# Mixture of experts in three parts of the tokens, and layer norms with a buffer for every tile

## The chip, the cores and the metric

One core of a Trainium2 chip runs the whole network as one program. The metric is the device time of one execution in microseconds (us); lower is better. Engines: PE (TensorE, matmuls and transposes), DVE (VectorE), ACT (ScalarE), POOL (GpSimd), SP (SyncE, which issues most DMAs).

## What is computed

Eight layers on x of 8 x 512 tokens with 128 channels, each `x = x + f(layernorm(x))`: a WKV attention, a mixture of experts, a landmark attention, the same mixture of experts again, a hyperbolic attention, a gated feed-forward, a causal attention, the gated feed-forward again. The change touches the mixtures of experts and the eight layer norms:

```python
def _layernorm(x, axis=-1, eps=1e-05):
    m = jnp.mean(x, axis=axis, keepdims=True)
    v = jnp.var(x, axis=axis, keepdims=True)
    return (x - m) / jnp.sqrt(v + eps)
...
gate_scores = jax.nn.softmax(jnp.einsum('btc,ce->bte', x, Wg) + bg, axis=-1)
h = jax.nn.relu(jnp.einsum('btc,ech->bteh', x, W1) + b1)
expert_out = jnp.einsum('bteh,ehc->btec', h, W2) + b2
topk_scores, topk_idx = jax.lax.top_k(gate_scores, TOP_K)
top_probs = jax.nn.softmax(topk_scores, axis=-1)
sel = jnp.take_along_axis(expert_out, topk_idx[..., None], axis=2)
out = jnp.sum(sel * top_probs[..., None], axis=2)
```

There are 8 experts with 512 hidden units, and each token uses two of them.

## The kernel before

The 4096 tokens are 32 tiles of 128 (`TILES`), a token in each partition. X holds them token by token in SBUF, XT turned round, channel by channel. A list of stages in `program` (L2766) runs a layer norm and then a layer, eight times; everything is unrolled, and each engine has its own program, tied to the others by semaphores.

**Layer norm** (L126). DVE takes the statistics, ACT the root, and then the tokens are scaled and turned: DVE scales six tiles of each pair of batches (L184), ACT two (L214), PE turns them (L198), ACT copies them from PSUM to XT (L218). The scaled tiles stand in `xn`, which has room for one pair of batches (eight tiles), so DVE and ACT wait for PE's `turned` (L181, L211) before they write over it. Ahead of the experts (layers 1 and 3) the layer norm is given `kept`, with room for all 32 tiles, since the experts read it afterwards; there these waits are absent.

**Experts** (L429). The tokens are split in two halves (`SIDES = 2`, 16 tiles each). For each half the rows (token, expert) are sorted by expert into a list in DRAM, `sent`: with 2 x 16 tiles of rows and up to a tile of padding for each expert, a half has 40 rooms of 128 rows (`ROOM`), and each room belongs to one expert (`owners`). The order of the work:

- PE and DVE work out gates, ranks, places (`place`) and owners (L521 to L683). PE's ranking matmuls are at L532 and L536, DVE's steps on the counts at L652 to L676. PE and ACT then turn the gate weights (L543, L609).
- POOL scatters the normed rows to `sent`: two indirect DMAs per token tile, first half and then second half, 64 in all (L508).
- SP loads four rooms at a time (a "quad", L490), three buffers deep. The first quad of a half waits for all 32 scatters of that half (L487). SP's queue is in order: two loads, then for each quad the load of the quad after next and the store of its results (L498).
- PE turns the quad's rows (L551); DVE copies them from PSUM (`take`, L695). For each room DVE copies the expert's first weights (`fetch`, L689, three buffers), PE multiplies (`up`, L562), ACT applies bias and relu (L617), and PE multiplies by the second weights (`down`, L572), two rooms behind `up`. `turn_rows` of the next quad stands ahead of the `up` of a quad's third room. After a quad's last `down` PE waits for its own matmuls (L576) and DVE copies the results out (`give`, L701).
- Between the two halves PE adds the second bias, weighted by the gates, for all eight batches (L584), DVE into X (L708).
- POOL gathers each half's results back by token once all stores of that half have landed, 32 indirect DMAs per half (L515), and at the end DVE adds them to X by quarters of the tokens, 16 operations each (L728, L731), each quarter when its gathers have landed (`gathered`, L725).

DVE's order around `take`, which the prediction speaks of:

```python
for q in range(ALL):
    for m in range(q * 4 + 3, min(q * 4 + 7, ALL * 4)):
        fetch(m)
        if m % 4 == 1 and q + 1 < ALL:
            take(q + 1)
    give(q)
```

`load_experts` (L413) sets the experts' weights and `xn` up for layers 0 to 3, and fills both lists `sent` once with rows of x, from SP beside the first layer norm, so that padding rooms hold numbers.

Of the kernel before, what the change touches and what calls it, by code (L numbers as in the profile page):

```python
# [125 lines left out]
def layernorm(nc, stage, X, XT, K, loads=(), arrived=None, kept=None):  # L126


    with ExitStack() as ctx:
# [5 lines left out]
        xn = s.sb("xn", [P, 2, QT, C]) if kept is None else None  # L135
        normal = lambda i, k, j: xn[:, k, j, :] if kept is None else kept[:, (i * 2 + k) * QT + j, :]
# [20 lines left out]
        def _(dve):  # L157
# [20 lines left out]
            for i in range(B // 2):  # L178
                for k in range(2):
                    if kept is None:  # L180
                        dve.wait_ge(turned[k], i + 1)  # L181
                    for j in range(DVE_TILES[k]):
                        t = bass.ds(i * (2 * QT) + (k * QT + j), 1)
                        ins = nc.vector.tensor_scalar(normal(i, k, j), flat(X[:, t, :]), rstd[:, t], shift[:, t], ALU.mult, ALU.add)  # L184
                    ins.then_inc(xn_ready, 1)

        @block.tensor
        def _(pe):
            for k in range(2):
                pe.sem_inc(turned[k], 1)  # L190
            for i in range(B // 2):
                for k in range(2):
                    pe.wait_ge(xn_ready, i * 2 + (k + 1))
                    pe.wait_ge(copied[k], i + 1)
                    for j in range(QT):
                        if k == 1 and j == DVE_TILES[1]:
                            pe.wait_ge(act_xn_ready, i + 1)
                        ins = nc.tensor.transpose(turned_ps[:, k, j * P:(j + 1) * P], normal(i, k, j), K["ident"])  # L198
                    ins.then_inc(turned[k], 1)

        @block.scalar
        def _(act):
# [6 lines left out]
            for i in range(B // 2):  # L209
                if kept is None:  # L210
                    act.wait_ge(turned[1], i + 1)  # L211
                for j in range(DVE_TILES[1], QT):
                    t = bass.ds(i * (2 * QT) + (QT + j), 1)
                    ins = nc.scalar.activation(normal(i, 1, j), flat(X[:, t, :]), ACT.Identity, bias=shift[:, t], scale=rstd[:, t])  # L214
                ins.then_inc(act_xn_ready, 1)
                for k in range(2):
                    act.wait_ge(turned[k], i + 2)
# [195 lines left out]
def load_experts(nc, s, D, sent):  # L413
# [10 lines left out]
    parts += [(rows[n:n + P * (TILES + 8) // 2], D["x"][0:P * (TILES + 8) // 2]) for rows in sent for n in range(0, P * (TILES + 8), P * (TILES + 8) // 2)]  # L424
# [4 lines left out]
def experts(nc, stage, X, XT, K, W, sent, returned, turn):  # L429

    with ExitStack() as ctx:
        s = Store(nc, ctx, stage)
        E = EXPERTS
        SIDES = 2
        MINE = TILES // SIDES
        QUADS = MINE * 2 // 4 + 2
        ROOM = QUADS * 4
        ALL = SIDES * QUADS
# [25 lines left out]
        rows_sent, rows_back = 16 * 2 * MINE, 16 * TILES // SIDES  # L464
# [18 lines left out]
        def _(sp):  # L483

            def load(q):
                if q % QUADS == 0:
                    sp.wait_ge(scattered[q // QUADS], rows_sent * (turn + 1))  # L487
                if q >= BUFS:
                    sp.wait_ge(turned, q - BUFS + 1)
                sp.dma_start(xs[:, q % BUFS], sent[q // QUADS][q % QUADS * 4 * P:(q % QUADS + 1) * 4 * P].rearrange("(n p) c -> p n c", p=P)).then_inc(xs_loaded[q % BUFS], 16)  # L490
# [3 lines left out]
            for q in range(ALL):  # L494
# [3 lines left out]
                sp.dma_start(returned[q // QUADS][q % QUADS * 4 * P:(q % QUADS + 1) * 4 * P].rearrange("(n p) c -> p n c", p=P), ys[:, q % BUFS]).then_inc(ys_stored[q % BUFS], 16)  # L498

        @block.gpsimd  # L500
        def _(pool):
            pool.wait_ge(W["loaded"], W["loads"])
            pool.wait_ge(place_ready, 1)
            for side in range(SIDES):
                for t in range(side * MINE, (side + 1) * MINE):
# [3 lines left out]
            for side in range(SIDES):  # L509
                for k in range(BUFS):  # L510
                    pool.wait_ge(ys_stored[k], 16 * len([q for q in range((side + 1) * QUADS) if q % BUFS == k]))
                for t in range(side * MINE, (side + 1) * MINE):
# [5 lines left out]
        def _(pe):  # L518
# [11 lines left out]
            for side in range(SIDES):  # L530
                for k in range(2):
                    nc.tensor.matmul(y_ps[:, 0].rearrange("p a b -> p (a b)")[:, side * 2 * P:(side + 1) * 2 * P], counts[:, side * 2 + k], K["precedes"][:, k * 2 * P:(k + 1) * 2 * P],  # L532
                                     start=False, stop=(k == 1 and side == 1))
            for side in range(SIDES):
                for k in range(2):
                    ins = nc.tensor.matmul(t_ps[:, 1, side * E:(side + 1) * E], counts[:, side * 2 + k], K["same_expert"], start=(k == 0 and side == 0), stop=(k == 1 and side == 1))  # L536
# [9 lines left out]
            def turn_rows(q):  # L546
# [3 lines left out]
                for k in range(4):  # L550
# [3 lines left out]
            def up(n):  # L554
                q, k = divmod(n, 4)
# [9 lines left out]
            def down(n):  # L565
                q, k = divmod(n, 4)
                e = pe.value_load(owners[0:1, n:n + 1], min_val=0, max_val=E - 1)
# [7 lines left out]
                if k == 3:  # L575
# [13 lines left out]
            for n in range(ALL * 4 + 2):  # L589
                if n < ALL * 4:  # L590
                    if n % 4 == 2 and n // 4 + 1 < ALL:
                        turn_rows(n // 4 + 1)
                    up(n)
                if n >= 2:
                    down(n - 2)
                    if n - 2 == QUADS * 4 - 1:
# [4 lines left out]
        def _(act):  # L601
# [9 lines left out]
            for n in range(ALL * 4):  # L611
                e = act.value_load(owners[0:1, n:n + 1], min_val=0, max_val=E - 1)
# [8 lines left out]
        def _(dve):  # L621
# [42 lines left out]
            for side in range(SIDES):  # L664
                mine = slice(side * 2 * MINE, (side + 1) * 2 * MINE)
                ins = nc.vector.tensor_tensor(flat_ranks[:, mine], positions[:, mine], first[:, side, None, :].to_broadcast([P, 2 * MINE, E]), ALU.add)
# [4 lines left out]
            for side in range(SIDES):  # L671
                ins = nc.vector.tensor_tensor(begun[:, side], base[:, side, None, :].to_broadcast([P, ROOM, E]), K["rooms"][:, :, None].to_broadcast([P, ROOM, E]), ALU.is_le)
# [12 lines left out]
            def fetch(n):  # L685
                e = dve.value_load(owners[0:1, n:n + 1], min_val=0, max_val=E - 1)
# [4 lines left out]
            def take(q):  # L691
                dve.wait_ge(turned, q + 1)
                if q >= 2:
                    dve.wait_ge(h_raw, (q - 1) * 4)
                nc.vector.tensor_copy(xt[:, q % 2].rearrange("c a b -> c (a b)"), t_ps[:, q % 2]).then_inc(xt_ready, 1)  # L695

            def give(q):
# [3 lines left out]
                nc.vector.tensor_copy(ys[:, q % BUFS], y_ps[:, order["quad", q] % 2]).then_inc(y_copied, 1)  # L701

            def add_bias(i):
                if i % (B // SIDES) == 0:
                    dve.wait_ge(scattered[i // (B // SIDES)], rows_sent * (turn + 1))
# [18 lines left out]
            for k in range(2 * SIDES):  # L724
                dve.wait_ge(gathered[k], rows_back * (turn + 1))  # L725
# [2016 lines left out]
def program(nc, D, out, saved, sent, returned, at, width):  # L2742
# [3 lines left out]
    with ExitStack() as ctx:  # L2746
# [27 lines left out]
        for i, stage in enumerate(stages):  # L2774
            if i == 0:
                layernorm(nc, "ln0", X, XT, K, expert_loads, expert_weights["loaded"])
# [60 lines left out]
```

## Time and profile before

| | |
|---|---|
| median of 3 runs | 2969.4 us (2966.18 to 2970.77) |
| the profiled execution, its own time | 2979.64 us |
| its span, first to last instruction | 2977.9 us |
| PE busy | 2004.3 us (67%) |
| DVE busy | 1758.0 us (59%) |
| ACT busy | 1341.9 us (45%) |
| POOL busy | 803.3 us (27%) |
| mean granted clock of PE | 0.83 |

The profiled execution is 10.2 us above the median of the runs. The busy shares are averages over eight unlike layers. In the profile's clock, 0 is the span's first instruction; the first expert stage runs from 338 to 644 us, the second from 1056 to 1364 us. A granted clock of 1.00 is 2.4 GHz, 0.50 is 1.2 GHz; a value between them is a mean over a stretch. PE's float32 matmuls stand in the trace as two records each.

### The profile page before, as it was taken

Reading aid. Unit: us, or ns where it says so; the run is one execution under the profiler, and the core shown is the slowest. Engines: PE = TensorE matmul, PEld = TensorE weight load, DVE = VectorE, ACT = ScalarE, POOL = GpSimd, SP = SyncE. Lnnn points to the kernel's source line nnn. Section 1 sums busy time; section 2 is a strip of 40 time slices with the busy share of each in tenths; the row PEclk is TensorE's granted clock in tenths of the full one; section 3 lists DMA queues with packets and bytes.
Section 4 is the critical chain, followed back from the end, with each engine's and each line's share of the span. In section 5 each row is a group of like instructions: output and inputs, shape, how many; then the busy total and the mean of one; then the engine's idle time right before and its main releaser. Section 6 shows DMA issues by size and latency. Waiting matters only on the chain. (4 is left out here: it accounts for less than half of the span.)

```text
span 2977.9 us, 49233 instructions
## 1 busy us (share of the span) xinstructions
PE 2004.3 (67%) x17229; PEld 1385.4 (47%) x17291; DVE 1758.0 (59%) x3434; ACT 1341.9 (45%) x2063; POOL 803.3 (27%) x519
## 2 busy tenths in 40 slices
PE   1776549907655647961577677676747588888868
PEld 1444449905533436950344344444434255555545
DVE  3666513343286432334599999999945366666642
ACT  2111124511100213431699999999932144444441
POOL 1000072240000025422577766777501100000000
PEclk8788679956877558985888989998868699999989
DMA  6000022210010002312000000000000100000000
GB/s 188 1 0 0 0 76 74 76 46 14 23 62 28 0 18 86 86 56 52 12 9 9 8 8 10 8 8 9 2 10 3 15 8 10 9 9 10 8 11 28
DMA packets 143571, 81.28 MB, mean 27 GB/s; under 512 B 79865, under 2 KB 133506, under 8 KB 142978
## 3 DMA queue, kind: packets, MB, share of 16 engines
q1 hardware_dynamic: 135170, 61.76, 7.9%
q0 software_dynamic: 8192, 16.79, 1.9%
q8 instruction: 124, 2.03, 0.3%
q14 instruction: 85, 0.70, 0.1%
HBM read 45.99 MB, written 28.31 MB: 25 GB/s over the span
## 5 line engine op out<-in xcount | busy, mean ns | idle before, releaser
L1760 POOL TENSOR_TENSOR hyp_log_u<-hyp_log_u,hyp_log_e 128x1024 f32<-128x1024 f32 x144 | 340.4, 2364 | 222.8 <-ACT hyp_log_u L1702 220.1
L508 POOL DMA_INDIRECT sent<-all_xn,moe_place x128 | 124.6, 973 | 813.1 <-DVE moe_place L670 774.6
L2691 DVE TENSOR_REDUCE dot_least<-dot_q_ps 128x1 f32<-128x128 f32 (+3 forms) x512 | 243.1, 489 | 150.2 <-PE dot_q_ps L2511 144.2
L617 ACT ACTIVATE moe_h<-moe_h_ps,all_b 128x128 f32<-128x128 f32 x640 | 183.0, 369 | 238.9 <-PE moe_h_ps L562 238.9
L1840 DVE COPY_PREDICATED hyp_dist<-hyp_near,hyp_log_u 128x1024 f32<-128x1024 uint16 x144 | 271.6, 1886 | 0.0
L2646 ACT ACTIVATE dot_weights<-dot_k_ps 128x1024 f32<-128x1024 f32 x160 | 163.9, 1024 | 124.4 <-PE dot_k_ps L2541 121.8
L1562 PE MATMUL hyp_e_ps<-hyp_nq_marked,hyp_nk 128*128 128x64 bf16 (+3 forms) x768 | 153.6, 263 | 81.1 <-ACT hyp_log_e L1696 28.8
L1818 DVE TENSOR_SCALAR_CACHE_REDUCE hyp_near<-hyp_e_ps 128x1024 bf16<-128x1024 f32 x144 | 176.0, 1222 | 49.5 <-PE hyp_e_ps L1563 40.2
L1572 PE MATMUL hyp_n_ps<-hyp_nq_plain,hyp_nk 128*128 128x64 bf16 (+3 forms) x768 | 116.9, 261 | 129.9 <-DVE hyp_dist L1835 129.8
L515 POOL DMA_INDIRECT moe_back<-returned,moe_place x128 | 123.0, 961 | 247.3 <-DMA returned<-moe_ys 209.5
L1835 DVE SCALAR_TENSOR_TENSOR hyp_dist<-hyp_n_ps,hyp_half_curve,hyp_log_e 128x1024 f32<-128x1024 f32 x144 | 184.3, 1280 | 3.7 <-ACT hyp_log_u L1702 3.7
L1702 ACT ACTIVATE hyp_log_u<-hyp_n_ps,hyp_numbers,hyp_params 128x1024 f32<-128x1024 f32 x144 | 174.5, 1212 | 26.0 <-PE hyp_n_ps L1577 13.1
L198 PE MATMUL ln_turned_ps<-all_const,ln_xn 128*128 128x128 f32 x192 | 41.9, 385 | 207.7 <-DVE ln_xn L184 207.4
L1710 ACT ACTIVATE hyp_dist<-hyp_dist,hyp_numbers,hyp_falloff 128x1024 f32<-128x1024 f32 x144 | 179.0, 1243 | 0.1
L562 PE MATMUL moe_h_ps<-moe_xt,moe_up_weights 128*128 128x128 f32 x1280 | 174.8, 281 | 2.2 <-DVE moe_xt L695 1.6
L572 PE MATMUL moe_y_ps<-all_W,moe_h 128*128 x1280 | 170.9, 277 | 0.2
L1696 ACT ACTIVATE hyp_log_e<-hyp_e_ps,hyp_numbers 128x1024 f32<-128x1024 f32 x144 | 160.6, 1115 | 22.7 <-DVE hyp_near L1818 22.3
L1706 ACT ACTIVATE hyp_log_u<-hyp_log_u,hyp_numbers 128x1024 f32<-128x1024 f32 x144 | 166.0, 1153 | 0.3 <-POOL hyp_log_u L1760 0.3
L562 PEld LDWEIGHTS moe_h_ps<-moe_xt,moe_up_weights 128*128 128x128 f32 x1280 | 161.5, 198 | 3.3 <-DVE moe_xt L695 2.4
L1572 PEld LDWEIGHTS hyp_n_ps<-hyp_nq_plain,hyp_nk 128*128 128x128 bf16 x768 | 66.7, 102 | 200.3 <-issue 185.2
L572 PEld LDWEIGHTS moe_y_ps<-all_W,moe_h 128*128 128x128 f32 x1280 | 157.5, 194 | 0.7 <-issue 0.6
L2541 PE MATMUL dot_k_ps<-dot_qs,dot_ks 128*128 128x512 f16 (+3 forms) x512 | 153.7, 301 | 0.0
(468 smaller groups left out, 4882.2 us busy)
## 6 DMA issues: line engine op xcount, KB each, us to landing
moe_xs<-sent SPq DMA_DIRECT2D x40, 256.0 KB, 3.2
returned<-moe_ys SPq DMA_DIRECT2D x40, 256.0 KB, 2.2
nys_edge_cols<-in_L_attn_b_adj_cols SPq DMA_DIRECT2D x16, 512.0 KB, 3.6
sent<-in_x SPq DMA_DIRECT2D x4, 1280.0 KB
dot_ks<-dot_kraw SPq DMA_DIRECT2D x128, 32.0 KB, 1.8
all_W<-in_L_ffn_W SPq DMA_DIRECT2D x1, 2048.0 KB
sent<-all_xn,moe_place POOLq DMA_INDIRECT x128, 2.2
moe_back<-returned,moe_place POOLq DMA_INDIRECT x128, 2.5
```

Of the source, the lines that this page charges most:

```text
L562: ins = nc.tensor.matmul(h_ps[:, n % 2, j, :], up_weights[:, n % 3, j * P:(j + 1) * P], xt[:, q % 2, k, :], start=True, stop=True)
L572: ins = nc.tensor.matmul(y_ps[:, order["quad", q] % 2, k, :], h[:, n % 3, j, :], W["W2"][:].rearrange("p e j c -> p (e j c)")[:, bass.ds(( ...
L617: ins = nc.scalar.activation(h[:, n % 3, j, :], h_ps[:, n % 2, j, :], ACT.Relu, bias=W["b1"][:, bass.ds(e * HC + j, 1)])
L1572: nc.tensor.matmul(n_ps[:, cols], keys_of(nk, g * PER, kind, k, x), nq_plain[:, b % 2, queries(kind, k)], start=True, stop=False)
L1702: nc.scalar.activation(log_u[:, t % SUMS], n_ps[:], ACT.Ln, scale=params[:, 0:1], bias=one).then_inc(log_u_done, 1)
L1706: nc.scalar.activation(a, a, ACT.Exp, scale=0.5, bias=near_bias).then_inc(near_done, 1)
L1710: nc.scalar.activation(a, a, ACT.Exp, scale=falloff[:], bias=lift).then_inc(weighed, 1)
L1760: nc.gpsimd.tensor_tensor(a, a, log_e2[:, t % 2], ALU.add).then_inc(sum_done, 1)
L1818: nc.vector.tensor_scalar(near[:, t % 3], e_ps[:, n % 2], 0.0, None, ALU.min, ALU.min, accum_out=least[:, t:t + 1]).then_inc(near_marked, 1)
L1835: nc.vector.scalar_tensor_tensor(dist[:, t % DIST], n_ps[:], half_curve[:], log_e2[:, t % 2], ALU.mult, ALU.add).then_inc(asym_done, 1)
L1840: nc.vector.copy_predicated(dist[:, (t - 1) % DIST], near[:, (t - 1) % 3].bitcast(mybir.dt.uint16), log_u[:, (t - 1) % SUMS]).then_inc(pic ...
L2691: nc.vector.tensor_reduce(least[:, G % 2, i, j:j + 1], o[:, 0:(i + 1) * P], AX.X, ALU.max, negate=True).then_inc(max_done, 1)
```

## The change

The experts work on three parts of 8, 16 and 8 token tiles instead of two of 16. The rooms are 2 x tiles + 7 in each part: 23 + 39 + 23 = 85, where there were 40 + 40 = 80. A quad has four rooms or, as the last one of each part, three: 6 + 10 + 6 = 22 quads, where there were 20. The scatters and gathers are as many as before (64 and 64 per expert stage), counted by part: 16 + 32 + 16. The second bias comes between the second part and the third. The four quarters at the end stay. The ranking matmuls of the middle part take two of the four chunks of counts, those of the outer parts one each. The layer norms always have a buffer for every tile, and DVE's and ACT's waits for PE's transposes go; where the experts follow, the buffer lives until the experts are done. The fill of `sent` takes six loads instead of four.

```diff
@@ layernorm
-        xn = s.sb("xn", [P, 2, QT, C]) if kept is None else None
-        normal = lambda i, k, j: xn[:, k, j, :] if kept is None else kept[:, (i * 2 + k) * QT + j, :]
+        xn = s.sb("xn", [P, TILES, C]) if kept is None else kept
...
-                    if kept is None:
-                        dve.wait_ge(turned[k], i + 1)
                     for j in range(DVE_TILES[k]):
...
-                if kept is None:
-                    act.wait_ge(turned[1], i + 1)
...
@@ load_experts
-    W["xn"] = s.sb("xn", [P, TILES, C])
-    W["scattered"] = [nc.alloc_semaphore(f"scattered{k}") for k in range(2)]
+    W["scattered"] = [nc.alloc_semaphore(f"scattered{k}") for k in range(3)]
...
@@ experts
-        SIDES = 2
-        MINE = TILES // SIDES
-        QUADS = MINE * 2 // 4 + 2
-        ROOM = QUADS * 4
-        ALL = SIDES * QUADS
+        SIDES = 3
+        TOKENS = [range(0, TILES // 4), range(TILES // 4, 3 * TILES // 4), range(3 * TILES // 4, TILES)]
+        ROOMS = [2 * len(tiles) + E - 1 for tiles in TOKENS]
+        ROOM = max(ROOMS)
+        QUADS = [(side, r, min(4, ROOMS[side] - r)) for side in range(SIDES) for r in range(0, ROOMS[side], 4)]
+        ALL = len(QUADS)
+        ROWS_IN = [(q, k) for q, (side, r, size) in enumerate(QUADS) for k in range(size)]
+        before = [sum(size for _, _, size in QUADS[:q]) for q in range(ALL + 1)]
+        room_of = [QUADS[q][0] * ROOM + QUADS[q][1] + k for q, k in ROWS_IN]
+        CHUNKS = [[0], [1, 2], [3]]
...
+        MIDDLE = next(q for q in range(ALL) if QUADS[q][0] == 2)
...
-                if q == QUADS:
+                if q == MIDDLE:
                     for i in range(B):
                         yield "bias", i
...
-                if q % QUADS == 0:
-                    sp.wait_ge(scattered[q // QUADS], rows_sent * (turn + 1))
+                side, r, size = QUADS[q]
+                if r == 0:
+                    sp.wait_ge(scattered[side], rows_sent[side] * (turn + 1))
...
-                    pool.wait_ge(ys_stored[k], 16 * len([q for q in range((side + 1) * QUADS) if q % BUFS == k]))
-                for t in range(side * MINE, (side + 1) * MINE):
+                    pool.wait_ge(ys_stored[k], 16 * len([q for q in range(ALL) if q % BUFS == k and QUADS[q][0] <= side]))
+                for t in TOKENS[side]:
...
+            for side, chunks in enumerate(CHUNKS):
+                for k, chunk in enumerate(chunks):
+                    nc.tensor.matmul(y_ps[:, 0].rearrange("p a b -> p (a b)")[:, chunks[0] * P:(chunks[-1] + 1) * P], counts[:, chunk], K["precedes"][:, k * 2 * P:k * 2 * P + len(chunks) * P],
+                                     start=False, stop=(chunk == 3))
...
-                if k == 3:
+                if k == QUADS[q][2] - 1:
                     pe.wait_ge(h_used, n + 1)
                     pe.sem_inc(y_raw, 1)
...
-                    if n % 4 == 2 and n // 4 + 1 < ALL:
-                        turn_rows(n // 4 + 1)
+                    q, k = ROWS_IN[n]
+                    if k == 2 and q + 1 < ALL:
+                        turn_rows(q + 1)
...
-                for m in range(q * 4 + 3, min(q * 4 + 7, ALL * 4)):
+                for m in range(before[q] + 3, min(before[q + 1] + 3, before[ALL])):
                     fetch(m)
-                    if m % 4 == 1 and q + 1 < ALL:
+                    if m == before[q] + 5 and q + 1 < ALL:
                         take(q + 1)
                 give(q)
-                if q == QUADS - 1:
+                if q == MIDDLE - 1:
                     for i in range(B):
                         add_bias(i)
...
@@ program
-            else:
-                layernorm(nc, f"ln{i}", X, XT, K, kept=expert_weights["xn"] if i in (1, LAST_MIXTURE) else None)
-            stage()
+            with ExitStack() as around:
+                kept = None
+                if i in (1, LAST_MIXTURE):
+                    kept = expert_weights["xn"] = Store(nc, around, "all").sb(f"xn{i}", [P, TILES, C])
...
+                    layernorm(nc, f"ln{i}", X, XT, K, kept=kept)
+                stage()
```

## Rows read from the trace of the kernel before

**Rows 1.** The page's first line.
```profile
span 2977.9 us, 49233 instructions
```

**Rows 2.** Waits, 371 to 645 us: engine, line, releaser; us in total, times, longest.
```profile
DVE all_X L728 <- DMA moe_back<-returned,moe_place: 31.4, 2, 15.7
...
PE moe_t_ps L551 <- DMA moe_xs<-sent: 36.0, 1, 36.0
```

**Rows 3.** Timeline, first expert stage, its head: start us, us, engine, line, operation [idle before].
```profile
390.80 0.96 POOL L508 DMA_INDIRECT sent<-all_xn,moe_place  x1 [0.30 <-issue]
...
411.00 0.95 POOL L508 DMA_INDIRECT sent<-all_xn,moe_place  x1 [0.30 <-issue]
...
413.25 1.54 SPq L490 DMA_DIRECT2D moe_xs<-sent  x3
...
416.27 1.09 PE L551 MATMUL moe_t_ps<-all_const,moe_xs 128*128 128x128 f32 x4 [35.96 <-DMA moe_xs<-sent]
...
418.14 3.68 PE L562 MATMUL moe_h_ps<-moe_xt,moe_up_weights 128*128 128x128 f32 x16 [0.78 <-DVE moe_xt L695]
...
430.25 0.36 SPq L498 DMA_DIRECT2D returned<-moe_ys  x1
...
431.19 1.13 POOL L508 DMA_INDIRECT sent<-all_xn,moe_place  x1 [0.31 <-issue]
```

**Rows 4.** Timeline, first expert stage, its end.
```profile
594.48 2.18 DVE L728 SCALAR_TENSOR_TENSOR all_X<-moe_back,moe_w,all_X 128x128 f32<-128x128 f32 x8
...
597.46 0.94 POOL L515 DMA_INDIRECT moe_back<-returned,moe_place  x1 [51.95 <-DMA returned<-moe_ys]
...
618.98 2.19 DVE L728 SCALAR_TENSOR_TENSOR all_X<-moe_back,moe_w,all_X 128x128 f32<-128x128 f32 x8 [15.64 <-DMA moe_back<-returned,moe_place]
...
639.11 2.19 DVE L728 SCALAR_TENSOR_TENSOR all_X<-moe_back,moe_w,all_X 128x128 f32<-128x128 f32 x8 [15.71 <-DMA moe_back<-returned,moe_place]
```

**Rows 5.** Timeline, first expert stage, one quad of its second half.
```profile
539.72 0.36 SPq L498 DMA_DIRECT2D returned<-moe_ys  x1
...
541.42 1.06 PE L562 MATMUL moe_h_ps<-moe_xt,moe_up_weights 128*128 128x128 f32 x8
...
541.95 0.68 DVE L695 COPY moe_xt<-moe_t_ps 128x512 f32<-128x512 f32 x1
...
543.21 1.06 PE L562 MATMUL moe_h_ps<-moe_xt,moe_up_weights 128*128 128x128 f32 x8
...
547.79 0.36 SPq L498 DMA_DIRECT2D returned<-moe_ys  x1
```

**Rows 6.** Busy time by stretch: length, PE, PEld, DVE, ACT, POOL, PEclk, DMA share, GB/s.
```profile
430.20:502.90 72.70, 69.98 (x614) 68.52 (x613) 27.16 (x55) 41.17 (x144) 17.41 (x18) 1.00 0.29 84
```

**Rows 7.** Timeline, first expert stage, routing.
```profile
362.50 2.42 PE L532 MATMUL moe_y_ps<-all_const,moe_counts 128*128 128x256 f32 x8
...
365.75 0.42 DVE L652 TENSOR_TENSOR moe_above<-moe_t_ps,all_const 128x256 f32<-128x256 f32 x1 [4.02 <-PE moe_t_ps L536]
```

**Rows 8.** Groups by line, 416.2 to 597.4 us; then L508 over the span (min/median/max).
```profile
L689 DVE COPY moe_up_weights<-all_W 128x512 f32 x77 | 33.9, 440 | 26.2 <-issue 17.3 <-PE moe_h_ps L562 7.7
...
L508 POOL DMA_INDIRECT sent<-all_xn,moe_place x29 | 28.2, 973 | 8.8 <-issue 8.8
...
L508 POOL DMA_INDIRECT sent<-all_xn,moe_place x128: 954/958/1236, 371.0 to 1170.5; - x128
```

**Rows 9.** L184's idle time and its releaser; ACT's timeline in two layer norms (kept, not kept).
```profile
  PE ln_turned_ps L198: 11.2, 18
...
1049.44 0.87 ACT L214 ACTIVATE all_xn<-all_X,ln_shift,ln_rstd 128x128 f32<-128x128 f32 x2
...
1051.58 0.87 ACT L214 ACTIVATE all_xn<-all_X,ln_shift,ln_rstd 128x128 f32<-128x128 f32 x2
...
2293.33 0.87 ACT L214 ACTIVATE ln_xn<-all_X,ln_shift,ln_rstd 128x128 f32<-128x128 f32 x2
...
2295.66 0.87 ACT L214 ACTIVATE ln_xn<-all_X,ln_shift,ln_rstd 128x128 f32<-128x128 f32 x2
```

More of the change, by code:

```diff
@@ L529, in _ @@
             pe.wait_ge(counts_ready, 1)
[L530 to L536, printed above, removed]
+            for side, chunks in enumerate(CHUNKS):
+                for k, chunk in enumerate(chunks):
+                    nc.tensor.matmul(y_ps[:, 0].rearrange("p a b -> p (a b)")[:, chunks[0] * P:(chunks[-1] + 1) * P], counts[:, chunk], K["precedes"][:, k * 2 * P:k * 2 * P + len(chunks) * P],
+                                     start=False, stop=(chunk == 3))
+            for side, chunks in enumerate(CHUNKS):
+                for chunk in chunks:
+                    ins = nc.tensor.matmul(t_ps[:, 1, side * E:(side + 1) * E], counts[:, chunk], K["same_expert"], start=(chunk == 0), stop=(chunk == 3))
             ins.then_inc(ranked, 1)
@@ L549, in turn_rows @@
                     pe.wait_ge(xt_ready, q - 1)
-                for k in range(4):
+                for k in range(QUADS[q][2]):
                     ins = nc.tensor.transpose(t_ps[:, q % 2, k * P:(k + 1) * P], xs[:, q % BUFS, k, :], K["ident"])
@@ L588, in _ @@
             turn_rows(0)
-            for n in range(ALL * 4 + 2):
-                if n < ALL * 4:
-                    if n % 4 == 2 and n // 4 + 1 < ALL:
-                        turn_rows(n // 4 + 1)
+            for n in range(before[ALL] + 2):
+                if n < before[ALL]:
+                    q, k = ROWS_IN[n]
+                    if k == 2 and q + 1 < ALL:
+                        turn_rows(q + 1)
                     up(n)
@@ L610, in _ @@
             act.wait_ge(owners_ready, 1)
-            for n in range(ALL * 4):
-                e = act.value_load(owners[0:1, n:n + 1], min_val=0, max_val=E - 1)
+            for n in range(before[ALL]):
+                e = act.value_load(owners[0:1, room_of[n]:room_of[n] + 1], min_val=0, max_val=E - 1)
                 act.wait_ge(h_raw, n + 1)
@@ L663, in _ @@
             flat_ranks = ranks[:].rearrange("p t j e -> p (t j) e")
-            for side in range(SIDES):
-                mine = slice(side * 2 * MINE, (side + 1) * 2 * MINE)
-                ins = nc.vector.tensor_tensor(flat_ranks[:, mine], positions[:, mine], first[:, side, None, :].to_broadcast([P, 2 * MINE, E]), ALU.add)
+            for side, tiles in enumerate(TOKENS):
+                mine = slice(2 * tiles[0], 2 * (tiles[-1] + 1))
+                ins = nc.vector.tensor_tensor(flat_ranks[:, mine], positions[:, mine], first[:, side, None, :].to_broadcast([P, 2 * len(tiles), E]), ALU.add)
             n.then(ins)
@@ L700, in give @@
                     dve.wait_ge(ys_stored[q % BUFS], 16 * (q // BUFS))
-                nc.vector.tensor_copy(ys[:, q % BUFS], y_ps[:, order["quad", q] % 2]).then_inc(y_copied, 1)
+                size = QUADS[q][2]
+                nc.vector.tensor_copy(ys[:, q % BUFS, 0:size], y_ps[:, order["quad", q] % 2, 0:size]).then_inc(y_copied, 1)
             def add_bias(i):
-                if i % (B // SIDES) == 0:
-                    dve.wait_ge(scattered[i // (B // SIDES)], rows_sent * (turn + 1))
+                if i == 0:
+                    for side in range(SIDES):
+                        dve.wait_ge(scattered[side], rows_sent[side] * (turn + 1))
                 dve.wait_ge(y_raw, order["bias", i] + 1)
@@ L723, in _ @@
             dve.wait_ge(b2_added, B)
-            for k in range(2 * SIDES):
-                dve.wait_ge(gathered[k], rows_back * (turn + 1))
+            for k in range(4):
+                dve.wait_ge(gathered[k], 16 * 2 * TILES // 4 * (turn + 1))
                 tiles = range(k * TILES // 4, (k + 1) * TILES // 4)
```

44 lines of the change are left out of this document (22 added, 22 removed).

## The prediction

> **What bounds the kernel now.** I read the page first, then the waits of the first expert stage, then its timeline engine by engine, then the two ends of that stage. The page says only that no engine is busy throughout a span of 2977.9 us [rows 1]; what an edit of one stage is worth must be read inside that stage. The waits of the first expert stage name two stops at which everything stands still [rows 2]. PE waits 36.0 us, once, for the first rows to come back into SBUF; DVE waits 31.4 us in two pieces for gathered rows at the end. Both are POOL's work. POOL issues one indirect DMA after the other, 1.26 us from start to start, and half of the 64 scatters must be out before SP may load anything: the 32nd starts at 411.00, the load goes at 413.25 (2.25 us later), PE's first transposes run at 416.27 [rows 3]. At the end the last store is followed by 32 gathers at 1.25 us each; DVE adds quarters three and four of the tokens only when their gathers land, at 618.98 and 639.11 [rows 4]. Between the two stops PE sets the pace: a group of four expert tiles (a quad of rooms) takes 547.79 - 539.72 = 8.07 us, two neighbouring tiles are 543.21 - 541.42 = 1.79 us apart [rows 5], and the granted clock is 1.00, the 2.4 GHz level [rows 6]. The second expert stage repeats all of this, with another 64 scatters and 64 gathers, so each term counts twice.
>
> **Head.** The first part now has 8 tiles, so the first load waits for 16 scatters, not 32. The 16th starts at 390.80, the 32nd at 411.00: minus 20.2 us per stage [rows 3]. What PE did in that time (transposing the gate weights) was over when its 35.96 us of idling began, at 380.3 [rows 3]; with the load at 390.8 + 2.25 = 393.1 it still waits some 16 us, so this cover holds. The longer routing arithmetic hardly counts: two DVE steps over 384 columns in place of 256 (0.42 us each now [rows 7], about half of that again by size), and a third small operation at three places, make about +0.65 us; PE's ranking matmuls shrink by a quarter of their 2.42 us [rows 7], -0.6. Taken as nothing, bounds -0.6 to +0.7. The owners' table grows too, but is read only after the wait for the rows.
>
> **Tail.** The last part has 16 gathers in place of 32: DVE's last quarter starts 20.1 us sooner (639.11 - 618.98) [rows 4]. Two covers must hold. DVE now adds three quarters, not two, beside the last gathers: each takes two lines of 2.18 us, so 3 x 4.4 = 13.2 us, from 594.48 to 607.7, before the landing at 618.98 [rows 4]. And POOL must be done with the middle part's 32 gathers when the last store lands: it idles 51.95 us there now [rows 4], and the last part is 17 tiles shorter, 17 x 8.07 / 4 = 34.3 us [rows 5]; 17.6 us are left. The first part's gathers come right behind the last scatter, long before anyone wants them.
>
> **Padding.** Rooms go from 40 + 40 to 23 + 39 + 23 = 85 expert tiles: 20 groups of four become 19 of four and 3 of three. A group of three costs 8.07 - 1.79 and one transpose of about 0.1 less, 6.2 us [rows 5]. 3 x 6.2 - 8.07 = +10.5 us per stage.
>
> **A new wait at each short group.** DVE turns the next group's rows over (L695) behind its third fetch of weights counted from the copy (L701) of the previous group, and ends at 541.95 + 0.68 = 542.63. In a group of four, PE wants those rows one tile later than that. In a group of three it wants them where the matmuls at 541.42 stand [rows 5]. So PE waits about 1.25 us at the seams between parts, two per stage (nothing follows the third short group): +2.5 us. Nothing shown has this wait; the bounds are 0 (DVE gets there sooner) and 2 us a seam (another fetch comes ahead).
>
> **The middle part's rows.** SP is an in-order queue: its load of the first middle group now stands ahead of the store of the fifth group and waits for scatters 17 to 48, issued beside compute. In the trace the 48th starts at 431.19, so its rows are out at 433.4 [rows 3]. SP asks after the fourth store: the first store came 430.25 - 413.25 = 17.0 us after the first load, so 393.1 + 17.0 + 3 x 8.07 = 434.3; PE turns that group right behind the fifth one's last matmul, at about 441.5 (the fifth store would be at 442.4), and a load takes 3.0 us [rows 3]. Spare: 441.5 - 3.0 - 433.4 = 5 us. Cost nothing while a scatter beside compute stays under 1.26 + 5/32 = 1.4 us from start to start.
>
> Does it stay there? Beside the expert matmuls 29 scatters average 973 ns, although DVE makes 77 copies of weights in that stretch; over both stages the median is 958 [rows 8]. The Trainium skill speaks against this change at just this place (SBUF — State Buffer, section "SBUF: two separate sides"): a float32 copy from SBUF to SBUF on DVE takes the ports that GpSimd shares and locks it out for the whole instruction, so that descriptors written by GpSimd stall. The Trainium skill gives a case there in which 620 ns became about 3100 ns; adding 2.5 us to 32 scatters would, as an estimate from it, turn each stage's gain into a loss of about 47 us, some 3060 us in all. The rows here disagree by 15 ns against 2500, so I keep the sum.
>
> **Layer norms.** Six of eight get a buffer for every tile and lose DVE's wait for PE, 11.2 us over 18 times [rows 9]. Almost all of it is cover for ACT: the two norms that already keep every tile step at 1051.58 - 1049.44 = 2.14 us per pair of batches, the others at 2295.66 - 2293.33 = 2.33 [rows 9], both at half clock. 0.19 us each; six norms have three such steps, and I take 12 of the 18 to be at half clock, an estimate: -2.3 us; bounds 0 and -11.2. The semaphore steps that go cost nothing worth counting. The two extra loads that fill the padded rows are issued beside the first norm and read hundreds of microseconds later: nothing.
>
> **Sum.** Per expert stage -20.2 - 20.1 + 10.5 + 2.5 = -27.3, twice -54.6, norms -2.3: -56.9 us. The profiled execution took 2979.64 us (span and 1.7 around it), so it would be 2922.7; the median of the runs stands 10.2 us under that execution, so the forecast is 2969.4 - 56.9 = 2912.5.
>
> **Rivals.** (a) *Scatters are slowed beside compute*, so SP's load of the middle part comes late, and the stores behind it. Place: the first seam; point: a start-to-start of (27.3 + 5 + 32 x 1.26) / 32 = 2.3 us cancels the gain. At double the present pace the stall is 32 x 1.26 - 5 = 35 us per stage, 8 more than the gain: 2969.4 + 16 - 2 = 2983, slower. Against it: 973 ns [rows 8]; for it: more scatters than now run beside compute. What the Trainium skill says of the shared ports (SBUF — State Buffer, above) would be its cause. 3%.
>
> (b) *The seams drop PE's clock.* At the restart after the long idling 16 matmuls, as many as one tile has (eight up, eight down), took 3.68 us, against 1.79 us from tile to tile at full clock [rows 3, 5], so a tile costs some 1.9 us more at half. If each of the four stalls cost one group of four at half clock: 4 x 4 x 1.9 = +30, 2943 us. Against it: each group has 8.07 - 4 x 1.79 = 0.9 us beside its tiles, for transposes and a drain, and the clock stays 1.00 [rows 5, 6]; a pause of 1.25 is not shown. 12%.
>
> (c) *It gains more.* DVE reaches the short groups in time (-5), and a pause of 16 us in place of 36 leaves PE at full clock when the experts start (1.9 us for those 16 matmuls, perhaps 3 with what follows, twice): 2901 us. 8%.
>
> (d) *The head does not move*, because something other than the part's own scatters holds the first load: then -20.1 + 13.0 per stage and the norms, 2953 us. The 2.25 us from the 32nd scatter to the load [rows 3] leaves little room. 2%.
>
> **Numbers.** The sum as told 75%, its own range 2903 to 2922 (seams 0 to 2 us each, norms 0 to -6, and a median that moves by a few us: the three runs spread over 4.6). With (c) below and a part of (b) above the range is 2898 to 2932; it leaves out (a), (d), most of (b) and the rim of (c) and of the sum. A measurement of this kernel can tell about 0.2%, 6 us, from no change. Only (a) is slower; a mixture of (b) and (d) could end within 0.2%: faster 0.95, same 0.02, slower 0.03.
>
> **What would show it.** Right: first load some 22 us after the first scatter in both stages; PE's idling ahead of it near 16 us; 16 gathers at the end and 20 us less of DVE's wait; 170 expert tiles, groups of four still at 8.07 us; about 1.2 us of PE waiting for L695's copy at the two seams; no wait for the middle part's load; norms shorter by half a microsecond at most. Wrong: scatters well over 1.4 us apart beside compute, a half clock behind the seams, or DVE still adding the third quarter when the last gather lands.

## The result and the profile after

The changed kernel takes 2919.1 us (median of 4 runs, 2917.61 to 2926.24) against 2970.1 for the kernel before (4 runs, 2966.18 to 2975.44): 0.9832 of the time, 95% interval 0.9809 to 0.9854, or 51.0 us less. The forecast was 2912.5, 56.9 us less. The profiled execution took 2926.24 us. The page's first line:

```profile
span 2924.4 us, 49907 instructions
```

Waits of the first expert stage, 365 to 640 us (engine, line, releaser: us in total, times, longest). They answer to [rows 2]:

```profile
PE moe_t_ps L552 <- DMA moe_xs<-sent: 14.3, 1, 14.3
```

PE's 36.0 us at the head are now 14.3. The timeline of the head answers to [rows 3]:

```profile
372.53 1.38 POOL L509 DMA_INDIRECT sent<-all_xn,moe_place  x1 [324.50 <-DVE moe_place L672]
...
394.42 1.52 SPq L490 DMA_DIRECT2D moe_xs<-sent  x3
...
397.51 1.09 PE L552 MATMUL moe_t_ps<-all_const,moe_xs 128*128 128x128 f32 x4 [14.32 <-DMA moe_xs<-sent]
399.38 3.65 PE L563 MATMUL moe_h_ps<-moe_xt,moe_up_weights 128*128 128x128 f32 x16 [0.78 <-DVE moe_xt L698]
```

The first scatter starts at 372.53, so the first load goes 21.9 us after it; it was 42.3. PE restarts as before, 16 records of matmuls in 3.65 us against 3.68: a pause of 14 us leaves it as slow as one of 36.

The seams, timeline of SP, DVE and PE:

```profile
435.69 0.36 SPq L499 DMA_DIRECT2D returned<-moe_ys  x1
436.16 0.43 SPq L490 DMA_DIRECT2D moe_xs<-sent  x1
...
445.98 0.68 DVE L698 COPY moe_xt<-moe_t_ps 128x512 f32<-128x512 f32 x1
...
446.72 1.16 PE L563 MATMUL moe_h_ps<-moe_xt,moe_up_weights 128*128 128x128 f32 x8 [1.15 <-DVE moe_xt L698]
...
527.58 1.16 PE L563 MATMUL moe_h_ps<-moe_xt,moe_up_weights 128*128 128x128 f32 x8 [1.58 <-DVE moe_xt L698]
```

The middle part's first load (436.16) follows the store ahead of it (435.69) at once: SP does not wait for scatters. PE waits 1.15 and 1.58 us for DVE's copy at the two short groups. Busy time by stretch around the first seam (length, PE, PEld, DVE, ACT, POOL, clock, DMA share, GB/s), and POOL's scatters over the span (min/median/max ns):

```profile
411.00:443.00 32.00, 30.91 (x271) 30.23 (x271) 11.88 (x25) 18.07 (x64) 24.46 (x25) 1.00 0.39 117
443.00:452.00 9.00, 7.45 (x63) 7.12 (x64) 3.49 (x7) 3.60 (x13) 6.98 (x7) 1.00 0.38 111
```

```profile
L509 POOL DMA_INDIRECT sent<-all_xn,moe_place x128: 954/958/1377, 372.5 to 1148.8; - x128
```

The clock stays 1.00 (2.4 GHz) through the seam, and the scatters' median is the 958 ns of [rows 8]. The end of the stage, timeline of DVE and POOL, answers to [rows 4]:

```profile
589.58 0.56 DVE L705 COPY moe_ys<-moe_y_ps 128x384 f32<-128x384 f32 x1 [4.45 <-PEq L578]
...
592.47 0.97 POOL L516 DMA_INDIRECT moe_back<-returned,moe_place  x1 [18.00 <-DMA returned<-moe_ys]
...
601.21 2.19 DVE L736 SCALAR_TENSOR_TENSOR all_X<-moe_back,moe_w,all_X 128x128 f32<-128x128 f32 x8
...
611.49 0.94 POOL L516 DMA_INDIRECT moe_back<-returned,moe_place  x1 [0.30 <-issue]
...
614.03 2.19 DVE L733 SCALAR_TENSOR_TENSOR all_X<-moe_back,moe_w,all_X 128x128 f32<-128x128 f32 x8 [10.64 <-DMA moe_back<-returned,moe_place]
616.26 2.19 DVE L736 SCALAR_TENSOR_TENSOR all_X<-moe_back,moe_w,all_X 128x128 f32<-128x128 f32 x8
622.23 3.54 DVE L160 BATCH_NORM_STATS2 ln_stats<-all_X  x15 [3.79 <-PEq L423]
```

POOL still idles 18.00 us before the last gathers. The third quarter's adds end at 603.4, hidden. But the next norm begins 3.8 us after DVE's last add (618.45), not right behind it. What stands between is listed under L423, the close of the stage's block (operation: ns min/median/max, first and last start):

```profile
L423 POOLq DRAIN  x2: 22604/22620/22636, 599.0 to 1297.3; - x2
...
L423 DVEq DRAIN  x2: 24/24/24, 618.7 to 1317.0; - x2
...
L423 DVEq EVENT_SEMAPHORE  x2: 21/21/21, 621.8 to 1320.1; - x2
```

POOL's queue, with its indirect DMAs, stands at its DRAIN from 599.0 for 22.6 us, until 621.7: 9.2 us past the end of the last gather's instruction (612.43). The engines meet there; DVE was ready at 618.7, and the drains of the other engines take 0.8 us at most and begin no later. In the kernel before, POOL's drain ended the stage too, at 645.3, which is 7.9 us after its last gather (637.41):

```profile
L431 POOLq DRAIN  x2: 22856/22860/22864, 622.5 to 1342.2; - x2
```

The two expert stages piece by piece, from the starts of the instructions named (us; first / second stage):

| from, to | before | after | change | forecast |
|---|---|---|---|---|
| norm's root, gates | 23.12 / 24.55 | 24.71 / 24.50 | +1.6 / -0.1 | 0 |
| picks, places | 10.93 / 11.66 | 11.35 / 11.87 | +0.4 / +0.2 | 0 (-0.6 to +0.7) |
| first scatter, first load | 42.29 / 41.88 | 21.89 / 21.61 | -20.4 / -20.3 | -20.2 |
| first load, last copy of results (`give`) | 180.62 / 181.33 | 195.16 / 198.04 | +14.5 / +16.7 | +13.0 |
| last copy, first of the last gathers | 3.59 / 3.59 | 2.89 / 2.88 | -0.7 / -0.7 | 0 |
| these gathers, first start to last end | 39.95 / 40.02 | 19.96 / 19.95 | -20.0 / -20.1 | -20.1 |
| DVE's last add done, next norm | 2.38 / 2.48 | 3.78 / 3.72 | +1.4 / +1.2 | 0 |
| whole stage, root to root | 327.25 / 329.68 | 304.68 / 306.80 | -22.6 / -22.9 | -27.3 |

(Rows that did not move, and 0.7 us between the next norm's first statistics and its root in the first stage, are left out.) So the experts give 45.5 us in this pair of profiles, where 54.6 were forecast; a further 7.6 us come from the hyperbolic layer, whose own code the change does not touch (823.3 to 815.7, from the root of its norm to the next).

### The profile page after: what moved, and what is told of

The parts are those of the page before. It is cut to its first block and busy times, and to the rows that moved or that the text cites. A ratio compares the mean times of both kernels' runs of the same rounds, so it can differ in the third digit from the quotient of the medians.

```text
span 2924.4 us, 49907 instructions
## 1 busy us (share of the span) xinstructions
PE 2023.5 (69%) x17461; PEld 1397.0 (48%) x17461; DVE 1763.7 (60%) x3460; ACT 1350.3 (46%) x2103; POOL 804.1 (27%) x519
## 5 line engine op out<-in xcount | busy, mean ns | idle before, releaser
L619 ACT ACTIVATE moe_h<-moe_h_ps,all_b 128x128 f32<-128x128 f32 x680 | 194.2, 368 | 215.6 <-PE moe_h_ps L563 215.5
L563 PE MATMUL moe_h_ps<-moe_xt,moe_up_weights 128*128 128x128 f32 x1360 | 186.0, 282 | 7.2 <-DVE moe_xt L698 6.6
L573 PE MATMUL moe_y_ps<-all_W,moe_h 128*128 x1360 | 181.4, 277 | 0.9 <-issue 0.8
L563 PEld LDWEIGHTS moe_h_ps<-moe_xt,moe_up_weights 128*128 128x128 f32 x1360 | 171.2, 198 | 9.1 <-DVE moe_xt L698 8.1
L1701 ACT ACTIVATE hyp_log_e<-hyp_e_ps,hyp_numbers 128x1024 f32<-128x1024 f32 x144 | 160.5, 1115 | 22.2 <-DVE hyp_near L1823 21.9
L573 PEld LDWEIGHTS moe_y_ps<-all_W,moe_h 128*128 128x128 f32 x1360 | 167.0, 194 | 1.6 <-issue 1.6
L2544 PE MATMUL dot_k_ps<-dot_shift,dot_pick 128*128 128x512 bf16 (+3 forms) x512 | 154.8, 302 | 0.8 <-ACT dot_shift L2641 0.8
```

What stands on the lines that cost most here:

```text
L563: ins = nc.tensor.matmul(h_ps[:, n % 2, j, :], up_weights[:, n % 3, j * P:(j + 1) * P], xt[:, q % 2, k, :], start=True, stop=True)
L573: ins = nc.tensor.matmul(y_ps[:, order["quad", q] % 2, k, :], h[:, n % 3, j, :], W["W2"][:].rearrange("p e j c -> p (e j c)")[:, bass.ds(( ...
L619: ins = nc.scalar.activation(h[:, n % 3, j, :], h_ps[:, n % 2, j, :], ACT.Relu, bias=W["b1"][:, bass.ds(e * HC + j, 1)])
```

## Experiments

Theory: the terms of the prediction, with POOL's drain at the end of the stage and the block of bias matmuls as what was missed. Rivals: that the norms carry part of the gain, that scatters beside compute are near their limit, and that the hyperbolic layer got shorter because of the change.

**The changed kernel once more** (no edit), beside the next three experiments.

> The changed kernel once more, so that the others are compared with it on one chip: -51 us against before, within 5.

2914.4 us, ratio 0.9809 (0.9779 to 0.9839). Its stages take 304.42 and 305.03 us: -47.5 for both. From the first load to the last copy they take 194.93 and 195.46 us, so of the second stage's +16.7 only 14.1 came again. The median is 57.7 us below that of the kernel before beside it, some 10 more than the stages give.

**The norms alone**: the kernel before with the norms of the change.

```diff
-        xn = s.sb("xn", [P, 2, QT, C]) if kept is None else None
+        xn = s.sb("xn", [P, TILES, C]) if kept is None else kept
...
-                    if kept is None:
-                        dve.wait_ge(turned[k], i + 1)
```

> The kernel before with the layer norms of the change and the experts still in two halves. If the norms' waits were cover for ACT, as the prediction took it: 0 to -3 us against before (-2.3 forecast), DVE's 11.2 us of idling gone from the trace, and each norm from its first scaling to its last copy shorter by 0.5 us at most. Rival: the idling was on the path, -9 to -11 us. Second rival: the 7.6 us by which the hyperbolic layer is shorter in the profile after come from the norms; then they show here too.

2972.9 against 2972.1 us, ratio 0.9988 (0.9967 to 1.001): no difference. L184's wait for PE [rows 9] is gone. ACT's timeline of the norm ahead of the causal attention, the root and the last copies to XT:

```profile
2290.93 0.23 ACT L203 ACTIVATE ln_std<-ln_var 128x32 f32<-128x32 f32 x1 [7.96 <-DVE ln_var L173]
...
2300.27 1.22 ACT L212 ACTIVATE all_XT<-ln_turned_ps 128x512 f32<-128x512 f32 x2
```

From root to end it takes 2301.49 - 2290.93 = 10.56 us; in the kernel before 11.27 (2288.78 to 2300.05). The forecast 3 x 0.19 = 0.57 for one norm, so its mechanism is there, 0.7 us; six of them would be 4 us at most, and the times put the whole between -10 and +3 us.

**The parts alone**: the changed kernel with the old norms.

```diff
-        xn = s.sb("xn", [P, TILES, C]) if kept is None else kept
+        xn = s.sb("xn", [P, 2, QT, C]) if kept is None else None
...
+                    if kept is None:
+                        dve.wait_ge(turned[k], i + 1)
```

> The change with the layer norms left as before. If the experts carry nearly all: -45 to -52 us against before, each expert stage 22 to 23 us shorter in the trace. Rival, the norms carry their share of the -51: -40 to -44.

2928.1 us, ratio 0.9855 (0.9822 to 0.9889), with stages of 304.29 and 305.29 us, as in the whole change. That is 44.0 us less than before, on the rim of what the rival expected (-40 to -44), and 13.7 above the median of the changed kernel beside it, with intervals that overlap. The norms alone give no such gain, and the profiles do not put it into the norms: the profile here is 11 us longer than the changed kernel's second, 3.6 of them in the landmark layer (391.2 us), 2.6 in the hyperbolic (811.0) and 4.4 in the causal attention (597.8), and the changed kernel's first profile shows 390.8, 815.7 and 596.8 there. So the times alone leave a share of the norms open; the traces show no more than the 0.7 us of a norm above.

**The seams taken away.** DVE copies a group's rows one fetch earlier behind a short group.

```diff
-                    if m == before[q] + 5 and q + 1 < ALL:
+                    if m == before[q] + (5 if QUADS[q][2] == 4 else 4) and q + 1 < ALL:
```

> The changed kernel, with DVE turning the next quad over one fetch sooner in a quad of three. If PE waits at the seams because that copy stands behind the third fetch: PE's wait of 1.15 and 1.58 us at the two seams falls to 0.1 to 0.5, 1 us per seam, 4 to 5 us over both stages against the changed kernel. Rival, the wait is for the middle part's rows or for the copy's own input: no change at the seams.

The waits for that copy shrink to 0.2 us each (waits, 396 to 580 us):

```profile
PEld moe_h_ps L563 <- DVE moe_xt L698: 0.4, 2, 0.2
```

From the first load to DVE's first bias add the stages take 135.40 and 136.77 us (138.56 and 138.75 after): ahead of the bias the waits are won back. But from the store ahead of the bias to the next it takes 22.26 and 22.61 us, where the changed kernel's second run has 20.78 and 21.13. That the missing waits cause this is not shown: with nothing edited, the same stretch takes 20.62 and 22.08 us in the two stages of the second profile of the kernel before, and where the waits are gone too (whole groups, below) 22.13 and 20.56. First load to last copy gains 1.4 and 0.5 us on the second run, 4 to 5 were expected for both, and the median (2913.7, ratio 0.9803, 0.9774 to 0.9833) shows nothing.

**More scatters beside compute.** 16 of the middle part's scatters are issued a second time, into rows that its results overwrite later.

```diff
+        AGAIN = 16
-        rows_sent = [16 * 2 * len(tiles) for tiles in TOKENS]
+        rows_sent = [16 * (2 * len(tiles) + AGAIN * (k == 1)) for k, tiles in enumerate(TOKENS)]
```

> The changed kernel, with 16 scatters more ahead of the middle part's first load (rows written to a list that is written over later). They take 16 x 1.26 = 20.2 us of POOL beside compute. With the spare 5 us of the prediction, the first load of the middle part comes 15 us late, and each expert stage is 15 us longer from its first load to its last copy (210 us, 195 before). Rival, the lock of GpSimd by DVE's copies: over 1.4 us from start to start beside compute, and more than 20 us of delay. Other rival, the wait does not bind: no delay.

SP's and PE's timelines:

```profile
432.73 0.36 SPq L500 DMA_DIRECT2D returned<-moe_ys  x1
452.55 0.36 SPq L491 DMA_DIRECT2D moe_xs<-sent  x1
...
455.43 1.11 PE L558 MATMUL moe_t_ps<-all_const,moe_xs 128*128 128x128 f32 x4 [15.58 <-DMA moe_xs<-sent]
```

The load waits until 452.55, 19.5 us past the 433.1 at which SP asked, and PE stalls 15.6. First load to bias grows by 16.3 and 15.4 us. Without the 16 scatters (20.2 us) the load could have gone at 432.4, and the stall is 3.9 us shorter than the load is late: the spare is about 0.7 + 3.9 = 4.6 us, of the 5 forecast. The scatters beside compute stay 1.27 us apart on average. The time was 2943.5 us in its one run.

**The head's gain taken back.** The same edit with the first part's scatters (`k == 0`), ahead of the first load.

> The changed kernel with 16 more scatters ahead of the first load (the first part's rows scattered once more, to rows that the results overwrite later), so that the gain at the head is taken back: first scatter to first load 21.7 + 16 x 1.26 = 41.9 us, each expert stage 20 us longer (about 325), and the hyperbolic layer begins some 40 us later than in the changed kernel, at about 1369 us, near the 1374.6 of before. If that layer's length hangs on when it begins or on how long PE idled at the head, it takes 820 us or more, as in before; if it hangs on three parts against two halves, or on neither, 808 to 816. The middle part's rows: the first part's compute starts 20 us later too, so no wait at the seam.

First scatter to first load: 42.08 and 41.80 us, as before the change; PE waits 34.2 us there. The stages take 321.10 and 327.23 us, the first 4 less than expected, 2.6 of it from the norm's root to the end of the gate matmuls (22.07 against 24.70 in the second run of the changed kernel), the second 2 more. The time was 2958.5 us in its one run.

**Who ends the stage?** First, DVE's last quarter is added in two eighths, so that its adds are done 2.1 us earlier. Second, five copies of 128x512 follow DVE's last add (they write a buffer that nothing reads any more).

```diff
-            for k in range(4):
+            for k, tiles in enumerate((range(0, 8), range(8, 16), range(16, 24), range(24, 28), range(28, 32))):
```

> The changed kernel, with the last quarter of DVE's adds in two halves, so that only four tiles wait for the last gathers. DVE's last add then ends 2.2 us sooner after the last gather. If POOL's drain at the end of the expert stage is what the next layer norm waits for, the time from the last gather's end to the next norm's first statistics stays at 9.8 us in both stages. Rival, DVE ends the stage: 7.6 us, 4.4 us less in all.

```diff
+            for r in range(5):
+                n.then(nc.vector.tensor_copy(ys[:, 0], up_weights[:, 0].rearrange("p (a b) -> p a b", a=4)))
```

> The changed kernel, with five copies of 128x512 on DVE behind its last add (work without use, some 2.5 us). If POOL's drain ends the stage, the time from the last gather's end to the next norm's statistics stays at 9.8 us, up to 10.2. Rival, DVE ends it: 12.3 us.

DVE's timeline of the first, then of the second:

```profile
612.61 1.14 DVE L735 SCALAR_TENSOR_TENSOR all_X<-moe_back,moe_w,all_X 128x128 f32<-128x128 f32 x4
619.65 2.62 DVE L160 BATCH_NORM_STATS2 ln_stats<-all_X  x11 [5.90 <-PEq L423]
```

```profile
615.85 2.27 DVE L739 COPY moe_ys<-moe_up_weights 128x512 f32<-128x512 f32 x5
619.56 2.62 DVE L160 BATCH_NORM_STATS2 ln_stats<-all_X  x11 [1.44 <-PEq L423]
```

The last gather ends at 609.84 and 609.76: the next norm begins 9.81 and 9.80 us later, and 9.80 in the changed kernel. Less work of DVE ahead of the drain's end gains nothing and more costs nothing: POOL's drain ends the stage. (2916.9 and 2916.6 us, one run each.)

**The bias spread out.** The earlier copy of the seams, and the eight bias batches one behind each of the middle part's last eight groups, not in one block. The spreading without the earlier copy was not run.

```diff
+        AFTER = {MIDDLE - B + i: i for i in range(B)}
...
-                if q == MIDDLE:
-                    for i in range(B):
-                        yield "bias", i
                 yield "quad", q
+                if q in AFTER:
+                    yield "bias", AFTER[q]
```

> The changed kernel with the earlier take of e2_seam, and with the eight bias batches one behind each of the middle part's last eight quads, no longer in one block. If the block costs 12.7 to 16 us because PE's clock falls to half in it, as the trace shows, then eight batches at full clock cost about 1 us each: 5 to 8 us less per expert stage, with the seams 12 to 20 us less than the changed kernel, 2895 to 2905 us. Rival, DVE's eight adds of 0.7 us then hold up the copies that PE waits for: no gain, or a loss of up to 5 us.

2899.1 us (6 runs, 2892.14 to 2905.78), ratio 0.9744 (0.9717 to 0.9772): below both kernels, and its interval lies below that of the changed kernel's second run. First the changed kernel's bias block in the second stage, PE's timeline and the clock by stretch in both stages:

```profile
1229.32 10.60 PE L585 MATMUL moe_y_ps<-all_b,moe_GT 8*128 8x128 f32 x48 [0.27 <-DVE all_X L713]
...
1242.47 1.92 PE L573 MATMUL moe_y_ps<-all_W,moe_h 128*128 x8
```

```profile
532.00:547.00 15.00, 15.00 (x89) 14.52 (x88) 7.49 (x13) 1.14 (x4) 9.60 (x10) 0.66 0.27 71
1228.00:1243.00 15.00, 14.73 (x72) 14.25 (x72) 6.45 (x11) 0.19 (x1) 10.27 (x11) 0.53 0.28 76
```

The kernel before has the same block, and the clock falls in it too:

```profile
502.00:517.00 15.00, 14.70 (x84) 14.18 (x84) 8.07 (x13) 1.63 (x6) 8.88 (x10) 0.66 0.26 72
1222.00:1237.00 15.00, 14.94 (x87) 14.52 (x88) 7.97 (x13) 1.29 (x5) 9.22 (x10) 0.67 0.27 72
```

And with the batches spread, the same two views:

```profile
492.55 1.12 PE L585 MATMUL moe_y_ps<-all_b,moe_GT 8*128 8x128 f32 x8 [0.30 <-PE moe_y_ps L573]
...
494.10 1.06 PE L563 MATMUL moe_h_ps<-moe_xt,moe_up_weights 128*128 128x128 f32 x8
```

```profile
480.00:560.00 80.00, 77.31 (x668) 75.02 (x667) 30.69 (x60) 41.13 (x144) 15.94 (x17) 1.00 0.26 72
```

In the block, 32 matmuls (64 records) that contract over only 8 rows run one after the other, with no gap of PE above 0.3 us, and yet the granted clock falls to the 1.2 GHz level within it; the experts' matmuls behind it start there too (1.92 us for eight records in place of 1.06). DVE's adds don't hold the block up: in the first stage DVE waits for its matmuls, 5.7 us in seven pieces. A batch between two groups keeps 1.00. First load to last copy falls to 187.79 and 188.65 us: 5.7 and 6.3 less than with the earlier copy alone.

**Whole groups**: 24, 40 and 24 expert tiles.

```diff
-        ROOMS = [2 * len(tiles) + E - 1 for tiles in TOKENS]
+        ROOMS = [2 * len(tiles) + E for tiles in TOKENS]
```

> The changed kernel with 24, 40 and 24 expert tiles (one more of padding in each part), so that every group is of four: the seam waits go (1.15 and 1.58 us), and PE turns rows and multiplies for 3 more tiles, 3 x 1.87 = 5.6 us, per stage: from the first load to the last copy 195.2 + 5.6 - 2.7 = about 198 us, the two stages 6 us longer together, 0.2% over the changed kernel. If a short group costs more than its two waits show, the padding would pay for itself: no difference or a gain.

The seam waits are gone, and first load to last copy takes 198.46 and 196.82 us, 3.5 and 1.4 more than in the changed kernel's second run. The time, 2918.7 us, ratio 0.9808 (0.9769 to 0.9846), does not tell it from the changed kernel: the 6 us expected are within the interval.

**The kernel before, profiled again** (no edit).

> The kernel before, profiled once more. The layer it leaves alone behind the second expert stage (hyperbolic, from one root of a layer norm to the next) took 823.3 us in the kernel before and 826.6 with the norms alone, both of two halves, against 808 to 816 in seven profiles of three parts. If that is a matter of two halves against three parts, it takes 820 us or more here; if a profile of any kernel scatters by that much, it can fall anywhere between 808 and 827. Expert stages: 327.3 and 329.7 us as in the other profile of before, within 1.

Busy time by stretch over the hyperbolic layer (columns as above), in the first profile of before, in this one, and in the changed kernel:

```profile
1375.00:2198.00 823.00, 536.77 (x5763) 319.77 (x5763) 702.92 (x882) 709.03 (x725) 527.20 (x254) 0.86 0.06 11
```

```profile
1373.00:2182.00 809.00, 522.65 (x5763) 313.22 (x5763) 695.42 (x882) 707.85 (x726) 528.26 (x254) 0.88 0.07 11
```

```profile
1329.00:2145.00 816.00, 523.46 (x5763) 312.00 (x5763) 699.82 (x885) 707.64 (x725) 527.15 (x254) 0.88 0.07 11
```

The same kernel takes 823 us there with a clock of 0.86 and 809 with 0.88, and the kernel with the head taken back, which enters that layer late (1365), takes 810. The changed kernel takes 816 in its first profile and 808 in its second. The layer scatters by as much as 14 us between profiles of one kernel, so the 7.6 us can't be credited to the change. With the norms alone it takes 826.6, so two halves show 823, 827 and 809, and the ten profiles of three parts 808 to 816: whether three parts make the long case rarer stays open. The expert stages of the kernel before, profiled again, are 325.68 and 330.92 us: 656.6 for both, 656.9 in the first profile.

## Why the prediction was right, and where it fell short

- **Head**: right, -20.4 and -20.3 for -20.2; the cover of 16 us was 14.3. Rival (d) falls.
- **Tail**: right for the gathers (-20.0 and -20.1) and for both covers: the third quarter is hidden, and POOL idles 18.0 us where 17.6 were forecast to be left. DVE's last quarter starts sooner as told; that the stage ends sooner by as much does not hold. What is late next was not asked: POOL's drain, which ended the stage before too, now ends 9.2 us after the last gather, where it ended 7.9 after it. That gives back 1.4 and 1.2 us, and the two experiments on DVE show that it is not DVE.
- **Padding and seams**: the mechanism right, the size 1.2 us short: +14.3 and +14.1 in the changed kernel's second profile for +13.0. The seams are 1.15 and 1.58 us for 1.25 each; the rest is padding, 11.6 for 10.5. Rival (c)'s first half (5 us from DVE reaching the short groups in time) did not happen, and with the waits taken away only 1.9 us were left of it; its second half falls with the restart of 3.65 us. In the profile after, the second stage's bias stretch took 3.2 us longer than the first's (24.01 against 20.78), and the clock fell further in it (0.53 against 0.66); the second stage with the head taken back has 24.01 as well, the run again 21.13.
- **The middle part's rows**: right, no wait; the spare is 4.6 us, and 16 scatters too many cost what the sum says. Rival (a) falls: the 46 scatters beside compute average 980 ns beside 82 copies of weights (396.2 to 589.6 us). Of the 53 scatters of both stages that overlap such a copy in time, the median is 958 ns and the longest takes 1185 ns. By the Trainium skill (SBUF — State Buffer, section "SBUF: two separate sides") such copies would lock GpSimd out and stall its descriptors; this case's trace does not bear that out: 980 ns there and a median of 958 over both stages.
- **Rival (b)**: falls, the clock is 1.00 across the seams. It does fall at a place that the prediction passed over, the bias block. As it falls there in the kernel before too, it is no term of the change; but the kernel that spreads the block and takes the seams away is the fastest, where taking the seams away alone showed nothing.
- **Norms**: -2.3 forecast, nothing that can be measured. The norm shown is 0.7 us shorter in the trace, a little over the half microsecond that was to be the most.
- **The sum**: -54.6 for the two stages; the profiles show -45.5 and -47.5. The terms that recur are, per stage, -20.3 - 20.0 + 14.2 + 1.3 + 0.3 (routing) - 0.7 (last copy to gathers) = -25.2, or -50.4, and 0.7 more ahead of the root behind the first stage, -49.7. What is left between the profiles lies in stretches that also move without the change: from root to gates the first stage took 23.1 and 22.1 us in two profiles of the kernel before, and 24.7 after; the bias stretch took 20.6 to 24.0. The step that missed was to end the stage with DVE's last add, and padding was a tenth too small (11.6 for 10.5).
- **Luck**: the medians moved by 51.0 us for 56.9 forecast, but the stages gave only 45.5 to 47.5 and the norms nothing that shows. The 3.5 to 5.5 us in between lie, as far as the profiles show, in layers whose own code is the same, where profiles of one kernel differ by more than that. That the time came so near the forecast is in part luck.

Open: why POOL's drain ends 7.9 us after the last gather in all three profiles of two halves and 9.2 in nine of three parts. With 16 more scatters of the middle part it ended 6.6 after it, and the norm began 7.2 us after it in place of 9.8, while 16 more of the first part left 9.8. Open too: when in the bias block the clock falls, and why the hyperbolic layer's clock differs between runs.

## What to carry to other kernels

When one engine's long list holds up a stage at both ends, uneven parts with short first and last ones cut both, and the price can be read beforehand: padding, one wait per seam, and the spare of the part behind it. Having shortened the end, ask again which queue ends last, the one that only has to drain included. And before a saving is credited to a layer that was not touched, profile the old kernel twice.

## What was not expected of the hardware

- POOL's drain behind its indirect DMAs takes 22.3 to 24.4 us from its start in twelve profiles and 19.3 to 19.6 in one (more scatters beside compute). It holds every engine at the end of a stage until 6.6, 7.9 or 9.2 us after the last gather, with one of these values in both stages of each profile.
- A block of 32 matmuls (64 records) over 8 rows runs with no gap of PE above 0.3 us, and the granted clock is 0.66 and 0.53 over the 15 us around it (0.66 and 0.67 in the kernel before); four of them (eight records) between full groups leave it at 1.00.
- The granted clock of the same layer was 0.86 or 0.88 in two profiles of one kernel: 823 or 809 us.
